# A two-block conditioned transformer on one core: sums in bank 7, a new last stage, and a new beginning

### Which function is being tuned?

```python
# block 0 (x: 16 x 128 x 128, cond: 16 x 128)
h = film(rmsnorm(x, norm1_w), cond, film1_w, film1_b)
Q = h @ q_w + q_b; K = h @ k_w + k_b; V = h @ v_w + v_b
attn = softmax(einsum('bnd,bmd->bnm', Q, K) * D ** -0.5)
x = x + (einsum('bnm,bmd->bnd', attn, V) @ proj_w + proj_b)
h = film(rmsnorm(x, norm2_w), cond, film2_w, film2_b)
x = x + gelu(h @ mlp_w1 + mlp_b1) @ mlp_w2 + mlp_b2
# block 1
mod = silu(c) @ ada_w.T + ada_b            # shift, scale and gate, twice
h = modulate(layernorm(x), shift_msa, scale_msa)
x = x + gate_msa * attention(h, mask, 16 heads, qkv_w, qkv_b, proj_w, proj_b)
h = modulate(layernorm(x), shift_mlp, scale_mlp)
x = x + gate_mlp * (gelu(h @ fc1_w.T + fc1_b) @ fc2_w.T + fc2_b)
```

### What was edited?

- The beginning: the first two groups of x are loaded before the attention weights. VectorE and GpSimd no longer clear q_pad and k_pad (32 KB in each of 128 partitions); GpSimd clears hid[1], and two DMAs copy it into all of both, behind the other loads. The mask's load moves from ScalarE's queue to SyncE's. Group 0's first norm is split: GpSimd scales two items and VectorE two; ScalarE and VectorE share its affine step as well. Group 1's sums of squares come from ScalarE. TensorE makes 10 products of the identity with itself before the film product and 6 behind it. The transposes of group 1 move behind the values of group 0.
- The middle: the scores of item 0 are made before the last two down projections of block 0's MLP, b_down(2) is cut in halves, the maxima of item 0 are turned through bank 7 before b_down(3), and its shift is sent ahead of the spread of the second group's q.
- The loop: the weighted sums of both halves go to bank 7 in place of banks 1 and 3, and normalisation's turn back, projection, residual and statistics come one step later. The first slot no longer waits for the copies of older sums.
- The last stage: the norm of the second group of items leaves the loop. VectorE does the affine step of groups 1 to 3 and copies the last sums, both of which ScalarE did. Banks and order are new.

```diff
 S_BANK = (0, 1, 0, 4)
 T_BANK = (2, 5, 2, 3)
-UP_BANK = (0, 2, 3, 1, 4)
+UP_BANK = (5, 2, 3, 0, 1) + (4, 2, 3, 0, 1) * 3
 DOWN_BANK = (5, 7)
...
         @block.sync
         def _(sp):
-            sp.dma_start(xs[:, 0:G], x[:, 0:G]).then_inc(s["x_in0"], 16)
+            for g in range(2):
+                sp.dma_start(xs[:, G * g:G * g + G], x[:, G * g:G * g + G]).then_inc(s[f"x_in{g}"], 16)
             for n, (a, b) in enumerate((("q", "x_end"), ("ada", "q1"), ("mlp1", "m_end"), ("q1", None))):
                 a, b = W_AT[a], W_AT[b] if b else W_ALL
                 sp.dma_start(W[:, a:b], weights[:, a:b]).then_inc(s[("w_attn0", "w_ada", "w_mlp0", "w_block1")[n]], 16)
                 if n == 0:
-                    for g in range(1, 4):
+                    for g in range(2, 4):
                         sp.dma_start(xs[:, G * g:G * g + G], x[:, G * g:G * g + G]).then_inc(s[f"x_in{g}"], 16)
-
-            sp.wait_ge(s["pad_zero"], 2)
+            sp.dma_start(mask_i, mask.rearrange("b n -> (b n)").partition_broadcast(128)).then_inc(s["mask_in"], 16)
+
+            zeros = hid[1][:].rearrange("p f b n -> p (f b n)")
+            sp.wait_ge(s["zero_ok"], 1)
+            for to in (q_pad, k_pad):
+                sp.dma_start(to[:].rearrange("p t b n -> p t (b n)"), zeros.unsqueeze(1).broadcast_to((128, 4, B * N)))\
+                    .then_inc(s["pad_zero"], 16)
+
+            sp.wait_ge(s["pad_zero"], 32)
             sp.wait_ge(s["aug_ok"], 3)
             sp.dma_start(aug_rows.rearrange("k b n -> b k n"), aug[:]).then_inc(s["aug_out"], 16)
...
             for b in range(B):
-                if b % G == 0 and b // G + 1 < B // G:
+                if b and b % G == 0 and b // G + 1 < B // G:
                     spread_q(b // G + 1)
                 if b % G == 1 and b // G + 1 < B // G:
                     spread_k(b // G + 1)
                 shift(b)
+                if b == 0:
+                    spread_q(1)
...
+            def warm(n):
+                for _ in range(n):
+                    mm(ps[:, 3, 0:N], ident[:], ident[:], start=True, stop=True, skip_group_check=True)
+
+            def a_first_norm():
+                for j in range(G):
+                    if j == 0:
+                        pe.wait_ge(s["a_xn"], 1)
+                    elif j == 2:
+                        pe.wait_ge(s["a_xd"], 1)
+                    ins = nc.tensor.transpose(bank(0 if j < 2 else 4)[:, j], xn[0][:, j], ident[:])
+                ins.then_inc(s["a_T"], 1)
...
                     pe.wait_ge(s["a_h"], g + 1)
+                    pe.wait_ge(s["a_hd"], 1)
                 mm(ps[:, 1 + n, :], w("qk"[n]), hT[g % 2][:], start=True, stop=True).then_inc(s[("a_Q", "a_K")[n]], 1)
...
-            def b_down(g):
+            def b_down(g, js=range(G)):
                 pe.wait_ge(s["b_gelu"], FC * (g + 1))
                 if g:
                     pe.wait_ge(s["b_res"], g)
-                for j in range(G):
+                for j in js:
                     for f in range(FC):
                         ins = mm(bank(5)[:, j], hid[g % 2][:, f, j], w("mlp2", C, C * f),
                                  start=(f == 0), stop=(f == FC - 1), skip_group_check=True)
-                ins.then_inc(s["b_M2"], 1)
+                    if j == G - 1:
+                        ins.then_inc(s["b_M2"], 1)
...
                 pe.wait_ge(s["c_max"], 4 * (b - 1) + (4 if b == 2 else 3))
                 if b > 2:
                     pe.wait_ge(s["c_exp"], 4 * (b - 3) + 3)
-                if b > 3:
-                    pe.wait_ge(s["c_oT"], 2 * (b - 3))
                 slot(b, 0)
...
                 pe.wait_ge(s["c_max"], 4 * b + 4)
-                nc.tensor.transpose(ps[0:16, 6, 3 * N:4 * N], nm[b % 2][:], ident[:]).then_inc(s["c_NT"], 1)
-
-            def weighted(b, e, to, at=0):
+                nc.tensor.transpose(ps[0:16, 6 if b else 7, 3 * N:4 * N], nm[b % 2][:], ident[:]).then_inc(s["c_NT"], 1)
+
+            def weighted(b, to):
                 v = vx[b // G % 2][:, b % G].rearrange("n (e j s c) -> n e j s c", e=2, j=4, s=2)
                 p = pT[b % 2].rearrange("n (e s) j q -> n e j s q", e=2)
-                for s2 in range(2):
-                    for j in range(4):
-                        ins = mm(ps[32 * j:32 * j + 32, to, at:at + N], v[:, e, j, s2], p[:, e, j, s2],
-                                 start=(s2 == 0), stop=(s2 == 1), skip_group_check=True)
+                for e in range(2):
+                    for s2 in range(2):
+                        for j in range(4):
+                            ins = mm(ps[32 * j:32 * j + 32, to, N * e:N * e + N], v[:, e, j, s2], p[:, e, j, s2],
+                                     start=(s2 == 0), stop=(s2 == 1), skip_group_check=True)
                 ins.then_inc(s["c_PV"], 1)
...
                 if b >= 5:
-                    pe.wait_ge(s["c_onT"], b - 4)
+                    back_b(b - 5)
                 if b + LEAD < B:
                     pe.wait_ge(s["c_h"], b + LEAD)
                     turn_x(b + LEAD)
-                if b >= 5:
-                    back_c(b - 5)
+                if b >= 6:
+                    back_c(b - 6)
 
             def behind(b):
 
-                pe.wait_ge(s["c_max"], 4 * b + 2)
-                pe.wait_ge(s["c_exp"], 4 * (b - 2) + 2)
                 if b >= 3:
                     pe.wait_ge(s["c_v"], (b - 3) // G + 1)
-                    weighted(b - 3, 0, 1)
-                    weighted(b - 3, 1, 3)
-                if b + LEAD < B:
-                    pe.wait_ge(s["c_h"], b + LEAD + 1)
-                if b >= 4:
-                    back_b(b - 4)
+                    pe.wait_ge(s["c_h"], min(b + LEAD + 1, B))
+                    if b >= 5:
+                        pe.wait_ge(s["c_onT"], b - 4)
+                    if b >= 6:
+                        pe.wait_ge(s["c_at"], b - 5)
+                    pe.wait_ge(s["c_exp"], 4 * (b - 2))
+                    weighted(b - 3, 7)
                 project(b)
...
                         pe.wait_ge(s["c_nm"], b)
+                    if b >= 4:
+                        pe.wait_ge(s["c_on"], b - 3)
                     (project_q, project_k, project_v)[b % G](g)
 
+            pe.wait_ge(s["ident_ok"], 2)
+            warm(10)
             pe.wait_ge(s["w_film"], 16)
             for j in range(4):
                 ins = mm(ps[:, 7, B * j:B * j + B], w(("film1", "film2")[j // 2], C, C * (j % 2)), w("cond", B),
                          start=(j == 0), stop=True, skip_group_check=True)
             ins.then_inc(s["film_mm"], 1)
-            pe.wait_ge(s["ident_ok"], 2)
-            a_norm(0)
+            warm(6)
+            a_first_norm()
 
             pe.wait_ge(s["w_attn0"], 16)
             mm(ps[:, 6, 0:C], w("vt"), w("proj"), start=True, stop=True).then_inc(s["wvp_mm"], 1)
             pe.wait_ge(s["bcol_ok"], 1)
             mm(ps[:, 5, 0:C], bcol[:], w("proj"), start=True, stop=True).then_inc(s["wvp_mm"], 1)
             a_qk(0, 0)
-            a_norm(1)
             a_qk(0, 1)
             a_value(0)
+            a_norm(1)
...
             project_k(0)
             b_up(3)
             project_v(0)
-            b_down(2)
-            pe.wait_ge(s["c_q"], 1)
-            for b in range(G, 2 * G):
-                turn_x(b)
 
             pe.wait_ge(s["aug_in"], 3 * 16)
+            pe.wait_ge(s["c_k"], 1)
             pe.wait_ge(s["b_gelu"], FC * 4)
             pe.wait_ge(s["c_qs"], 16)
             pe.wait_ge(s["c_ks"], 16)
             whole_scores(0)
-            b_down(3)
-            pe.wait_ge(s["c_vinit"], 4)
-            pe.wait_ge(s["c_k"], 1)
-            pe.wait_ge(s["c_h"], 2 * G)
+            b_down(2, range(2))
+            for b in range(G, 2 * G):
+                turn_x(b)
+            b_down(2, range(2, 4))
             turn_maxima(0)
             whole_scores(1)
+            project_q(1)
+            b_down(3)
             pe.wait_ge(s["c_nm"], 1)
-            project_q(1)
             turn_x(LEAD + 1)
             pe.wait_ge(s["c_q"], 2)
             project(1)
...
                 behind(b)
-                if b in (12, 14):
+                if b == 12:
                     pe.wait_ge(s["c_nm"], b)
                     pe.wait_ge(s["c_on"], b - 3)
-                    m_norm("d_", (b - 12) // 2, 6)
+                    m_norm("d_", 0, 6)
 
             shifted(B - 2)
-            pe.wait_ge(s["c_max"], 4 * B)
-            pe.wait_ge(s["c_exp"], 4 * (B - 2))
-            pe.wait_ge(s["c_oT"], 2 * (B - 3))
-            whole_scores_t(B - 2, (0, 5, 2, 3))
+            pe.wait_ge(s["c_max"], 4 * (B - 1) + 3)
+            pe.wait_ge(s["c_exp"], 4 * (B - 3) + 3)
+            whole_scores_t(B - 2)
             back_a(B - 4)
             turn_maxima(B - 1)
+            back_b(B - 5)
+            back_c(B - 6)
+            pe.wait_ge(s["c_max"], 4 * B)
+            pe.wait_ge(s["c_v"], B // G)
+            pe.wait_ge(s["c_exp"], 4 * (B - 2))
```

(256 more changed lines are left out.)

1 line of the change is left out of this document (removed).

### What did one profiled run look like?

The page is one execution under the profiler, slowest core; times in us unless marked ns, Lnnn a source line. Parts: engine busy times, 40 slices in busy tenths (PEclk is TensorE's granted clock), DMA queues, the critical chain, the costliest instruction groups (busy, mean ns, idle before and its releaser), DMA issues.

```text
span 205.6 us, 5630 instructions
## 1 busy us (share of the span) xinstructions
PE 174.1 (85%) x2218; PEld 132.8 (65%) x2218; DVE 123.3 (60%) x349; ACT 111.8 (54%) x283; POOL 104.2 (51%) x167
## 2 busy tenths in 40 slices
PE   0338999999699998498999999996989789969993
PEld 0334777768367796276777777775777654657693
DVE  5958569978204157545686668669797314276223
ACT  2014686790874651146667765663858766558410
POOL 8689993999910819840044433538162074383000
PEclk9999999999999999859999999999999999999999
DMA  5990000021810200200011001100000000001102
GB/s 128 412 374 11 0 2 5 6 45 38 325 83 0 102 3 2 92 17 5 2 56 56 6 5 56 56 2 5 6 5 6 2 3 2 3 0 51 51 3 102
DMA packets 4134, 10.92 MB, mean 53 GB/s; under 512 B 524, under 2 KB 1116, under 8 KB 3804
## 3 DMA queue, kind: packets, MB, share of 16 engines
q1 hardware_dynamic: 3644, 8.83, 12.0%
q10 hardware_dynamic: 464, 1.73, 2.3%
HBM read 7.24 MB, written 1.09 MB: 41 GB/s over the span
## 4 chain that ended last, share of the span: by engine, by line
PE 71%; DVE 14%; ACT 7%; issue 4%; POOL 1%; DMA 1%; SPq 0%; ACTq 0%; POOLq 0%
PE ps L337 11%; PE ps L289 7%; PE ps L299 7%; PE ps L308 7%; PE ps L281 7%; DVE nm L967 5%; PE ps L402 4%; PE ps L239 4%; PE ps L341 4%; PE ps L227 4%; ACT hT L632 4%; DVE q_pad L808 3%; ACT shared L706 3%; PE ps L331 2%; PE ps L265 2%
## 5 line engine op out<-in xcount | busy, mean ns | idle before, releaser
L967 DVE TENSOR_REDUCE nm<-ps 128x4 f32<-128x512 f32 x64 | 42.0, 683 | 18.8 <-PE ps L337 18.5
L706 ACT ACTIVATE shared<-ps 128x512 f32<-128x512 f32 x64 | 34.5, 597 | 28.0 <-PE ps L341 28.0
L337 PE MATMUL ps<-k_pad,q_pad 32*128 32x128 f32 x512 | 36.9, 291 | 6.6 <-DVE nm L967 3.0
L337 PEld LDWEIGHTS ps<-k_pad,q_pad 32*128 32x128 f32 x512 | 31.4, 194 | 14.8 <-issue 7.1
L341 PE MATMUL ps<-q_pad,k_pad 32*128 32x128 f32 x512 | 36.8, 292 | 0.4 <-ACT oT L716 0.4
L1141 POOL TENSOR_TENSOR gated<-attn,gate 128x128 f32<-128x128 f32 x16 | 7.3, 454 | 52.6 <-ACT attn L722 52.5
L341 PEld LDWEIGHTS ps<-q_pad,k_pad 32*128 32x128 f32 x512 | 31.0, 194 | 1.3 <-issue 1.3
L1056 POOL TENSOR_TENSOR rstd<-var_eps,half 128x4 f32<-128x4 f32 x16 | 16.3, 1022 | 23.1 <-DVE var_eps L831 15.7
L632 ACT ACTIVATE hT<-ps,shift,scale 128x128 f32<-128x128 f32 x48 | 18.1, 463 | 13.3 <-PE ps L227 13.1
L402 PE MATMUL ps<-shared,vx 128*32 128x128 f32 x512 | 17.3, 276 | 0.0
L299 PE MATMUL ps<-hT,W 128*128 128x512 f32 x32 | 15.3, 603 | 1.6 <-ACT hT L632 1.6
(11 more groups left out here) (116 smaller groups left out, 335.3 us busy)
## 6 DMA issues: line engine op xcount, KB each, us to landing
gate<-gates SPq DMA_DIRECT2D x1, 2048.0 KB, 7.1
xs<-x SPq DMA_DIRECT2D x4, 256.0 KB, 9.1
gate<-mask ACTq DMA_DIRECT2D x1, 1024.0 KB, 9.2
q_pad<-apT SPq DMA_DIRECT2D x4, 256.0 KB, 2.4
k_pad<-apT SPq DMA_DIRECT2D x4, 256.0 KB, 2.4
W<-weights SPq DMA_DIRECT2D x1, 768.0 KB, 11.8
out<-xs SPq DMA_DIRECT2D x3, 256.0 KB, 2.3
W<-weights SPq DMA_DIRECT2D x1, 512.0 KB, 10.6
```

The lines of the kernel that those rows point to most:

```text
L337: return mm(bank(to)[:, t], q_pad[some, t, b], k_pad[some, t, b], start=True, stop=True, skip_group_check=True)
L706: a(pT[b % 2][:, r], bank(of), ACT.Exp, scale=HD ** -0.5).then_inc(s["c_exp"], 1)
L967: v.tensor_reduce(nm[b % 2][:, 4 * r:4 * r + 4], bank(of), AX.X, ALU.max, negate=True).then_inc(s["c_max"], 1)
```

### How fast was the old version?

| what | value |
|---|---|
| median of 3 runs (lowest to highest) | 207.74 us (207.51 to 208.64) |
| profiled execution | 207.51 us, span 205.6 us |
| granted TensorE clock, mean share of full speed | 0.983 |
| busy: PE / DVE / ACT / POOL | 174.1 / 123.3 / 111.8 / 104.2 us |
| chain that ended last, by engine | PE 71%, DVE 14%, ACT 7%, issue 4%, POOL 1%, DMA 1% |
| bytes moved by DMA | 10.92 MB; 128, 412 and 374 GB/s in the first three fortieths of the span |

### What was predicted before the run?

The kernel was taken to be bound by TensorE nearly everywhere (busy 174.1 us); gains of 5.5, 4 and 3.5 us sum to 13 us, from 207.7 to about 195 us: predicted 195.0 us, range 190.5 to 200.0.

### Did it help?

Run time went down by 7.7%.

The changed kernel took 192.45 us (median of 4 runs, 191.69 to 194.83) against 208.17 us for the kernel before in the same comparison; the ratio is 0.9235, 95% interval 0.9183 to 0.9286. Ratios leave out executions that took over 1.5% longer than the fastest of their kernel, while medians and ranges hold all. The profiled execution took 191.69 us, the shortest of the changed kernel, as the 207.51 us of the kernel before were the shortest there.

The account below looks back on a forecast made before the run.

Parts of the forecast that it names:

- The beginning: Kernel start: without VectorE's clear, first query product at about 10 us, not 16.38; first scores wait about 1 us; 5.5 us won.
- The middle: Ahead of item 2's first slot: two b_downs cover the chain from item 0's maxima to its shift; 4 us won.
- loop and end: Attention loop and last stage: affines of 1.51 and 1.16 us leave, ScalarE's exponentials lose queued copies; 3.5 us of perhaps 6.
- The rival: Clearing q_pad and k_pad: 8.4 MB of transfers at 128 GB/s end near 80 us, kernel about 225 us; slower 0.04.

### Why the forecast came out, and where it was too small

The forecast was 195.0 us, faster, by 5.5 us in the beginning, 4 us in the middle and 3.5 us in loop and end. Measured were 192.45 us, ratio 0.9235 (0.9183 to 0.9286), and in the traces 5.3, 3.7 and 6.7 us. The time lies inside the range; the third term was half of what it should have been.

**The main cause is that TensorE no longer stands and waits in three places, at the start, ahead of block 1's attention loop and in the last stage; with the second of these waits a low granted clock behind it went too.** The span fell from 205.6 to 189.9 us, and the part of it in which TensorE stands from 31.5 to 16.8 us. Part of what now fills the start is no work: the identity products there take 5.7 us. TensorE's other products take 6.7 us less than before, 2.65 us of it at the start of the loop, where the clock had been low.

*The beginning (forecast 5.5 us, measured 5.3 us).* The forecast blamed VectorE's clear of q_pad, 6.88 us, behind which the first statistics began at 9.36 us. With VectorE's and GpSimd's clears put back alone, the changed kernel took 196.38 us, about 4 us more, and its statistics began at 9.36 us again. That is shown, the wait and the clock behind it together. The rest, some 1.3 us, belongs to the other changes of the beginning together; they were not taken apart. The forecast had 1 us for the wait of the first scores in the new order, which was too small: it is 2.27 us, since ScalarE makes the second group's affine step ahead of the keys. The first query product came 5.99 us earlier in exchange.

*The rival, clearing by transfer too slowly.* It did not happen: the two 4 MB transfers were down near 37 us (the forecast had 42 us), with 412 to 433 GB/s in the slices of the page, and ScalarE's Gelus that overwrite the zeros began 9 us later, at 46.22 us (the forecast had 49 us).

*The middle (forecast 4 us, measured 3.7 us).* Turning the first maxima ahead of the last down projection of block 0 takes their shift (the row that is sent to q_pad) off TensorE's path. With the old order put back, the way from the last up projection of block 0 to the first scores of item 2 was 3.68 us longer. Shown.

*Loop and end (forecast 3.5 us, measured 6.7 us): the step that was mis-sized.* The forecast priced the wait ahead of the loop by its length alone and did not read the clock behind it. In the kernel before, TensorE stood for 2.2 of the 5 us from 80 us on, and the granted clock was 0.58 and 0.73 in the two stretches of 5 us behind. With identity products that fill these gaps and nothing else changed, the kernel before took 205.05 us instead of 208.31 us, ratio 0.9846 (0.9832 to 0.9861): the clock was 1.00, and the stretch from the first scores of item 2 to the fourth copy of turned maxima took 11.02 us instead of 13.43 us. So 2.4 of the 3.1 us won there are clock; with the old order of the middle in the changed kernel, the clock fell to 0.50 there again. The Trainium skill (TensorE: Matmul & The Clock Gate, Part 1) says that half rate is the default state and activity releases it, with 1.2 and 2.4 GHz as the two levels. The trace agrees, with 0.50 and 1.00 as the lowest and highest stretches seen and the fractions between them being means over both.

*The end.* It gave 3.7 us. That this is near the forecast's 3.5 us for loop and end is luck, as the forecast's main reason fell. That reason was that ScalarE is relieved of copies around the exponentials TensorE waits for: with these copies and the affine steps back on ScalarE, in the new order, the stretch from the last copy of turned maxima to the end took 40.6 us against 40.4 us. What is left is the new order of products. Between the first and second down projections of block 1, where 2.3 of the 3.7 us lie, TensorE had waited 1.6 us for an affine step and now does not. With the transposes that this step reads put back behind the first down projection, TensorE waited 1.46 us for it again: it is the place of the transposes that takes the step off the path, and not the engine that makes it. That run lost about 6 us in all (ratio 0.9523, interval 0.9472 to 0.9575), because VectorE's later statistics and norm came later as well; TensorE waited 3.84 us more for that norm, at a low clock behind. The 1.4 us ahead of the first down projection were not taken apart; ScalarE's early Gelu on a spare tile, which loads the Gelu table ahead of its first use, is among what is new there.

*The loop's other steps.* Moving one of the two affine steps of block 1's MLP norm out of the loop and the sums into bank 7 gave nothing that lasts: from the 4th to the 15th copy of turned maxima the kernels took 57.9 and 58.0 us. A wait in that stretch, with a granted clock of 0.66 for 5 us behind it in the changed kernel, may have taken what they gave; no run tells these apart.

### What carries over to other kernels?

Price a wait of TensorE twice: by its length, and by the granted clock in the stretches behind it; products of no use that fit into the gap show in one run which part is the clock's. Large clears that hold a busy engine at the start can go by transfer behind the loads, if their landing is checked against the first reader. When work is moved to another engine, look at what stands behind it in that engine's program: with its input early, VectorE's affine step was harmless, and with its input late, from the same place, it held back a norm and some six microseconds of the kernel.

### What did the runs show of the hardware that was not expected?

- In the kernel before, the granted clock reads 1.00 in the first 14 us, and yet the film products took 1.89 us, against 0.96 us for the same eight behind ten identity products. The row of the clock alone does not tell how fast TensorE is at the start.
- Identity products can also be in the way. In the profiled execution with the last stage's copies put back on ScalarE, the second six took 2.91 us, not 1.58 us, and the first transposes behind them began at 10.21 us instead of 8.77 us.
- The same wait of 2.27 us for the first scores was followed by a granted clock of 1.00 in the changed kernel's profiled execution and of 0.50 from 18 to 20 us in that other one. It was 0.50 there too in the runs with the old order of the middle and with the third group's transposes put back, which have the same beginning. So the changed kernel's trace, its shortest execution (191.69 to 194.83 us in all), shows the beginning at its best.
- Four operations of VectorE that scale 128 x 128 float32 took 1.12 us while GpSimd stood, 1.52 us beside GpSimd's 128 x 128 operations and 5.31 to 5.33 us beside its 128 x 512 operations. The Trainium skill (GPSIMD Engine Reference, Key points) says that the two share their SBUF interfaces. The trace agrees: each of the four then took about as long as one of GpSimd's, 1.33 against 1.27 us. In the changed kernel this lies under the first down projection and costs nothing.
